# Signs and own strips stored contiguously in DRAM, loads cut in halves, residual lines laid out later

**Profile.** One profiled execution on the slowest core, in us unless ns is written; L12 is line 12 of the kernel. 1 busy time (PEld: TensorE's weight loads), 2 busy tenths in 40 slices (PEclk: granted clock), 3 DMA queues, 4 the chain that ended last, 5 costly groups with the idle time before them and its releaser, 6 DMA issues. The chain is left out here.

```text
span 2808.7 us, 52402 instructions; the slowest of 8 cores (2784.4 to 2808.7 us)
## 1 busy us (share of the span) xinstructions
PE 2531.6 (90%) x20244; PEld 1276.2 (45%) x20244; DVE 1503.6 (54%) x2527; ACT 1336.6 (48%) x1721; POOL 922.4 (33%) x1280
## 2 busy tenths in 40 slices
PE   1889889999999979999856199999999999999969
PEld 0334358888888746666511033333333333333322
DVE  7154316767666632222133366676666777777742
ACT  2144322222221110000012199999999999999920
POOL 1111111111111000000032266666666666666631
PEclk9999999999999989999978599999999999999989
DMA  7889851012111579889289800101000111111121
GB/s 209 267 283 310 288 172 38 30 44 68 35 36 34 166 201 231 238 229 244 83 197 169 135 18 26 26 25 27 26 26 25 34 35 35 40 36 36 32 62 44
DMA packets 183407, 299.11 MB, mean 106 GB/s; under 512 B 52420, under 2 KB 142680, under 8 KB 168280
## 3 DMA queue, kind: packets, MB, share of 16 engines
q1 hardware_dynamic: 133208, 242.10, 30.4%
q10 hardware_dynamic: 41216, 23.55, 4.7%
q0 software_dynamic: 8736, 30.11, 3.8%
HBM read 247.97 MB, written 45.63 MB: 105 GB/s over the span
## 5 line engine op out<-in xcount | busy, mean ns | idle before, releaser
L1791 ACT ACTIVATE smp_away<-smp_t 128x1024 int32<-128x1024 f32 (+1 forms) x1056 | 1008.1, 1012 | 63.2 <-PE smp_t L1700 44.1
L1802 DVE SCALAR_TENSOR_TENSOR smp_picked<-smp_away,smp_line 128x512 f32<-128x512 int32 x1024 | 658.0, 684 | 320.4 <-PE smp_line L1734 314.2
L1901 POOL TENSOR_SCALAR smp_near<-smp_away 128x512 f32<-128x512 int32 (+1 forms) x1056 | 673.3, 640 | 390.2 <-ACT smp_away L1791 370.2
L1734 PE MATMUL smp_line<-smp_near,ready_image 64*64 64x512 f32 (+1 forms) x4352 | 545.8, 576 | 1.6 <-DVE smp_picked L1802 0.5
L1696 PE MATMUL smp_t<-ready_coords,ready_spread 64*64 64x512 bf16 x2048 | 406.1, 390 | 59.3 <-PEq L37 57.5
L1700 PE MATMUL smp_t<-ready_coords,ready_spread 64*64 64x512 bf16 x2048 | 401.9, 390 | 0.0
L1755 PE MATMUL smp_value_ps<-smp_picked,ready_fold 128*32 128x256 f32 x4096 | 327.2, 391 | 0.8 <-DVE smp_picked L1802 0.8
L651 PE MATMUL att_proj<-feats_coarse,att_w_coarse 128*128 128x512 f32 x768 | 306.1, 399 | 8.3 <-POOL att_w_fine L876 8.3
L653 PE MATMUL att_proj<-feats_fine,att_w_coarse 128*128 128x512 f32 x768 | 300.2, 391 | 0.0
L652 PE MATMUL att_proj<-feats_coarse,att_w_fine 128*128 128x512 f32 x768 | 299.9, 390 | 0.0
L1696 PEld LDWEIGHTS smp_t<-ready_coords,ready_spread 64*64 64x64 bf16 x2048 | 112.8, 105 | 397.8 <-issue 203.9
(11 more groups left out here) (205 smaller groups left out, 2405.9 us busy)
## 6 DMA issues: line engine op xcount, KB each, us to landing
fr_slots<-in_Wv_w_dram SPq DMA_DIRECT2D x64, 1024.0 KB, 7.2
late_rows<-in_Wout_w_dram SPq DMA_DIRECT2D x32, 2048.0 KB, 14.6
planes<-off_out ACTq DMA_DIRECT2D x8, 1536.0 KB, 21.3
ready_coords<-planes SPq DMA_DIRECT2D x256, 48.0 KB
attended<-exp_lines ACTq DMA_DIRECT2D x32, 264.0 KB, 21.8
off_x_in<-attended SPq DMA_DIRECT2D x8, 1056.0 KB
w_ring<-in_pool_pixels_dram SPq DMA_DIRECT2D x16, 512.0 KB, 5.3
fr_x<-in_tokens_dram POOLq DMA_DIRECT2D x16, 512.0 KB, 10.0
```

Of the source, the lines that this page charges most:

```text
L1734: last = pe.matmul(line[half * SIDE:(half + 1) * SIDE, 0:n], image[slot][i * SIDE:(i + 1) * SIDE, :], rhs, start=True, stop=True)
L1791: act.activation(away[step % AWAY_RING][:, :, 0:n], t_ps[s][:, :, 0:n], ACT.Abs, scale=ONE).then_inc(away_done, 1)
L1802: dve.scalar_tensor_tensor(to, by, ONE, line, ALU.subtract, ALU.mult).then_inc(picked_done, 1)
L1901: pool.tensor_scalar(near[w % X_RING][:, 0:n], away[step % AWAY_RING][:, 0, 0:n], -1.0 / ONE, 1.0, ALU.mult, ALU.add).then_inc(weight_done, 1)
```

**Timings so far.**

| what | value |
|---|---|
| time, median of 3 runs | 2806.99 us (lowest 2804.18) |
| profiled execution: its time / span of the slowest core | 2810.47 us / 2808.7 us |
| offset stage in it, first load issue to first matmul of the sampling loop | 1412.79 to 1611.53 us |
| DMA share and rate, 1440 to 1500 us | 0.85, 207 GB/s |
| DMA share and rate, 1500 to 1570 us | 1.18, 149 GB/s |
| DMA share and rate, 1570 to 1600 us | 0.54, 149 GB/s |
| TensorE (PE) busy, 1440 to 1500, 1500 to 1570, 1570 to 1600 us | 44.21, 34.91, 0.00 us |
| sampling loop, 2000 to 2400 us: PE busy, clock, DMA share | 399.59 us, 1.00, 0.12 |
| stores of signs `sides<-off_out`, 24 of them in 1500 to 1640 us | 64.0 KB each, 13.3 us from issue to landing |
| stores of own strips `own<-off_strip`, 4 in all | 561.0 KB each, 36.0 us from issue to landing |

**Computes.**

```python
off = conv(x, W_ref, 3x3, "SAME") + b_ref        # 8 fields of 4 offsets, 2 axes, on each core
offs = concatenate([off, zeros, 2.0 - off])      # 9 places per channel
coords = offs + base                             # rows and columns of the samples
samp = grid_sample_zeros(x, coords[..., 0], coords[..., 1])
scr = samp.transpose(3, 4, 0, 1, 2).reshape(B, Hh, Ww, Cc, KE)
out = einsum("bhwck,ck->bhwc", scr, W_ws) + b_ws
return out.transpose(0, 3, 1, 2) + x
```

**Modification.** The signs go to a tensor with the phase ahead of the pixels, so that a row of a store is one run of 1024 bf16 (2,048 bytes) where it was 16 runs of 64; the load of signs, `side_of`, now takes runs of 64 elements where it took runs of 256. `own` has the phase ahead of its lines, so that a strip is stored in one run of 17 (or 16) lines of 66 floats, where every line was a run by itself. The lines that serve as residual are copied from `own` to a new tensor `residual` in row order, by four DMAs from DRAM to DRAM in pair 2 of the loop. The group loads of the offset stage are cut into one pair of DMAs for each unit, with a semaphore each.

```diff
-        x_loaded = [sem(f"x_loaded{s}") for s in range(IN_SLOTS)]
+        x_loaded = [[sem(f"x_loaded{s}{u}") for u in range(UNITS)] for s in range(IN_SLOTS)]
...
-                since(sp, conv_done, (g - IN_SLOTS + 1) * UNITS)
-                sp.dma_start(x_in[s][0:PHASES * CH].rearrange("p b g w -> p b (g w)"),
-                             attended[b:b + IMAGES, :, :, 0:16, :].rearrange("b r c g w -> (r c) b (g w)")
-                             ).then_inc(x_loaded[s], 16)
...
+                for u in range(UNITS):
+                    lines, below = (slice(u * ROWS_OF_UNIT + d, (u + 1) * ROWS_OF_UNIT + d) for d in (0, 1))
+
+                    since(sp, conv_done, (g - IN_SLOTS) * UNITS + u + 1)
+                    sp.dma_start(x_in[s][0:PHASES * CH, :, lines, :].rearrange("p b g w -> p b (g w)"),
+                                 attended[b:b + IMAGES, :, :, lines, :].rearrange("b r c g w -> (r c) b (g w)")
+                                 ).then_inc(x_loaded[s][u], 16)
...
                     for r in range(PHASES):
-                        sp.dma_start(own[:, r:PHASE_ROWS * PHASES:PHASES, :],
-                                     strip[r][:].rearrange("p (g w) -> p g w", w=PAD)).then_inc(own_stored, 16)
+                        skip = 0 if r else 1
+                        sp.dma_start(own[:, (r - 1) % PHASES, 0:PHASE_ROWS - skip].rearrange("i g w -> i (g w)"),
+                                     strip[r][:, skip * PAD:]).then_inc(own_stored, 16)
...
-                if u == 0:
-                    pe.wait_ge(x_loaded[s], (g // IN_SLOTS + 1) * 32)
+                pe.wait_ge(x_loaded[s][u], (g // IN_SLOTS + 1) * 32)
...
                 for r in range(PHASES):
-                    act.dma_start(sides[b:b + IMAGES].rearrange("b f (g r w) -> r (b f) g w", r=PHASES, w=SIDE)[r],
-                                   out[s][r:FULL:PHASES, SIDES, :].rearrange("p (g w) -> p g w", w=SIDE)
-                                   ).then_inc(stored[s], 16)
+                    act.dma_start(signs[b:b + IMAGES, :, r].rearrange("b c m x -> (b c) m x"), out[s][r:FULL:PHASES, SIDES, :]
+                                  ).then_inc(stored[s], 16)
...
-        return [(self.image[q % 2][i * SIDE:(i + 1) * SIDE, :], own[q * PAIR + i, 1:1 + SIDE, 1:1 + SIDE]) for i in range(PAIR)]
+        return [(self.image[q % 2][i * SIDE:(i + 1) * SIDE, :], own[q * PAIR + i, :, 0:SIDE // PHASES, 1:1 + SIDE]
+                 .rearrange("r g w -> g r w")) for i in range(PAIR)]
...
-        fields = sides[b, c * FIELD:(c + 1) * FIELD, :].rearrange(
-            "b m (k h s e x) -> b s e m k h x", h=2, s=2, e=2, x=COLS // 2)
-        return [(self.side[r * QUARTER + 8 * s:r * QUARTER + 8 * s + 8, :].rearrange("p (h x) -> p h x", h=2), fields[r // 2, s, r % 2])
+        fields = signs[b, c].rearrange("b r m (k h s e w) -> b s e (m k h) r w", h=2, s=2, e=2, w=SIDE)
+        return [(self.side[r * QUARTER + 8 * s:r * QUARTER + 8 * s + 8, :], fields[r // 2, s, r % 2])
                 for r in range(GROUP) for s in range(2)]
...
             def body(q, slot, before, after, unit):
+                if q == LAY_AT:
+                    for r in range(PHASES):
+                        sp.dma_start(residual[:, r:SIDE:PHASES, :], own[OWN_IMAGES:, r, 0:SIDE // PHASES, :]
+                                     ).then_inc(residual_laid, 16)
                 if unit is not None:
+                    sp.wait_ge(residual_laid, PHASES * 16)
...
-    sides = dram("sides", (BATCH, FIELDS, PIX), BF16)
+    signs = dram("signs", (BATCH, OWN_CH, PHASES, FIELD, PIX // PHASES), BF16)
...
-    own = dram("own", (OWN_IMAGES + OWN_ROWS, PHASE_ROWS * PHASES, PAD))
+    own = dram("own", (OWN_IMAGES + OWN_ROWS, PHASES, PHASE_ROWS, PAD))
+    residual = dram("residual", (OWN_ROWS, SIDE, PAD))
```

More of the change, by code:

```diff
@@ L1142, with offset_planes @@
 BAND_ROWS = PHASES + TAPS - 1
-def offset_planes(nc, attended, w_ref, b_ref, first_row, own_rows, own, planes, sides, ready, ins):
+def offset_planes(nc, attended, w_ref, b_ref, first_row, own_rows, own, planes, signs, ready, ins):
     with ExitStack() as ctx:
@@ L1203, in load @@
                 s, b = g % IN_SLOTS, g * IMAGES
-                since(sp, conv_done, (g - IN_SLOTS + 1) * UNITS)
-                sp.dma_start(x_in[s][0:PHASES * CH].rearrange("p b g w -> p b (g w)"),
-                             attended[b:b + IMAGES, :, :, 0:16, :].rearrange("b r c g w -> (r c) b (g w)")
-                             ).then_inc(x_loaded[s], 16)
-                sp.dma_start(x_in[s][PHASES * CH:K].rearrange("p b g w -> p b (g w)"),
-                             attended[b:b + IMAGES, 0:BAND_ROWS - PHASES, :, 1:17, :].rearrange("b r c g w -> (r c) b (g w)")
-                             ).then_inc(x_loaded[s], 16)
+                for u in range(UNITS):
[4 more added lines that the diff above has]
+                                 ).then_inc(x_loaded[s][u], 16)
+                    sp.dma_start(x_in[s][PHASES * CH:K, :, lines, :].rearrange("p b g w -> p b (g w)"),
+                                 attended[b:b + IMAGES, 0:BAND_ROWS - PHASES, :, below, :].rearrange("b r c g w -> (r c) b (g w)")
+                                 ).then_inc(x_loaded[s][u], 16)
             for axis in range(2):
@@ L1234, in _ @@
                     sp.wait_ge(stored[0], STORES)
-                    for to, src in ready.of_pair(0, own, planes, sides):
+                    for to, src in ready.of_pair(0, own, planes, signs):
                         sp.dma_start(to, src).then_inc(ready_loaded, 16)
@@ L1438, in edges_of, with side_of, of_pair @@
                 for row, first in ((0, PARTS), (XROW, 0)) for part in range(PARTS)]
-    def side_of(self, q, sides):
+    def side_of(self, q, signs):
         b, c = images(q)
-        fields = sides[b, c * FIELD:(c + 1) * FIELD, :].rearrange(
-            "b m (k h s e x) -> b s e m k h x", h=2, s=2, e=2, x=COLS // 2)
-        return [(self.side[r * QUARTER + 8 * s:r * QUARTER + 8 * s + 8, :].rearrange("p (h x) -> p h x", h=2), fields[r // 2, s, r % 2])
+        fields = signs[b, c].rearrange("b r m (k h s e w) -> b s e (m k h) r w", h=2, s=2, e=2, w=SIDE)
+        return [(self.side[r * QUARTER + 8 * s:r * QUARTER + 8 * s + 8, :], fields[r // 2, s, r % 2])
                 for r in range(GROUP) for s in range(2)]
-    def of_pair(self, q, own, planes, sides):
+    def of_pair(self, q, own, planes, signs):
         coords = [load for m in range(FIELD) for load in self.coords_of(q, m, planes)]
-        return [*coords, *self.edges_of(q, planes), *self.image_of(q, own), *self.side_of(q, sides)]
+        return [*coords, *self.edges_of(q, planes), *self.image_of(q, own), *self.side_of(q, signs)]
     def loads(self, ins):
@@ L1466, with sample_and_weigh @@
 PICK_SCALE = -1.0 / ONE
-def sample_and_weigh(nc, own, planes, sides, samples, ready):
+def sample_and_weigh(nc, own, residual, planes, signs, samples, ready):
     with ExitStack() as ctx:
@@ L1542, in sample_and_weigh @@
         split_done = sem("split_done")
+        residual_laid = sem("residual_laid")
+        LAY_AT = 2
         off_stored, rest_stored = sem("off_stored"), sem("rest_stored")
@@ L1632, in load_unit @@
                 sp.dma_start(x_in[s][:].rearrange("p r w -> p (r w)"),
-                             own[OWN_IMAGES + u // UNITS * CH:OWN_IMAGES + (u // UNITS + 1) * CH,
-                                 1 + u % UNITS * UNIT_ROWS:1 + (u % UNITS + 1) * UNIT_ROWS, :]
+                             residual[u // UNITS * CH:(u // UNITS + 1) * CH, u % UNITS * UNIT_ROWS:(u % UNITS + 1) * UNIT_ROWS, :]
                              .rearrange("c (t r) w -> t c (r w)", r=TWO)).then_inc(x_loaded[s], 16)
             def body(q, slot, before, after, unit):
+                if q == LAY_AT:
+                    for r in range(PHASES):
+                        sp.dma_start(residual[:, r:SIDE:PHASES, :], own[OWN_IMAGES:, r, 0:SIDE // PHASES, :]
+                                     ).then_inc(residual_laid, 16)
                 if unit is not None:
+                    sp.wait_ge(residual_laid, PHASES * 16)
                     since(sp, y_done, unit - 1)
@@ L1652, in body @@
                         store(q - 1)
-                        load(ready.side_of(q, sides), side_loaded)
+                        load(ready.side_of(q, signs), side_loaded)
                     if after:
@@ L1965, in phase_lane, with finish_images @@
     return r % 2 * (ROW_PHASES // 2 * CH) + r // 2 * CH
-def finish_images(nc, own, samples, ready, out, y_stored):
+def finish_images(nc, residual, samples, ready, out, y_stored):
     with ExitStack() as ctx:
@@ L2038, in _ @@
                 sp.dma_start(x_in[s][:].rearrange("p r w -> p (r w)"),
-                             own[OWN_IMAGES + i * CH:OWN_IMAGES + (i + 1) * CH,
-                                 1 + u % UNITS * UNIT_ROWS:1 + (u % UNITS + 1) * UNIT_ROWS, :]
```

(12 more changed lines are left out.)

**Outcome.** New time over old: 0.9844, so faster.

| | before | after |
|---|---|---|
| median of the runs, disturbed ones left out | 2806.99 us | 2765.31 us |
| ratio to before | | 0.9844, 95% interval 0.9833 to 0.9855 |
| profiled execution: its time / span of the slowest core | 2810.47 / 2808.7 us | 2764.70 / 2762.9 us |
| offset stage, mean of 8 cores | 193.3 us | 148.0 us |
| sampling loop and finish, mean of 8 cores | 1197.9 us | 1201.7 us |

Some executions of every kernel fall into a slower state in which the cores of one die show a lower clock; they are left out here, in the table and in the ratio. The stage is taken on each core from SyncE's first load issue in it to the first matmul of the sampling loop, the rest from there to the core's end. The stage gave back 45.3 us, the loop took 3.8 us more: 41.5 us net on a mean core, 45.8 us between the slowest cores.

A forecast was written before the change was run, and what follows sets the result against it. The prediction took the offset stage to be bound by DMAs and their issuing queues, not arithmetic. About 70 us off the stage, all on the path, with 1 us allowed for the residual copy, gave 2,738 us, range 2,712 to 2,762.

The forecast's parts named there:

- Cutting the loads of a group in halves: At the start of the offset stage, halved first loads were to let TensorE start about 4 us earlier.
- ScalarE's cycle of "about 12 us, 9 of work and waits and 3 of issue": In the offset stage, ScalarE's time per group of four images was to fall to about 12 us.
- head and tail: Parts of the offset stage outside the group cycles, included in the forecast of about 125 to 130 us for eight groups.
- The DMA term: Offset stage's DMA time: 174 us falling to some 105, about 35 us of engine time each from sign and own packets.
- the two terms: Offset stage: ScalarE's group cycles giving 125 to 130 us, and DMA time falling to some 105; stage loss about 70 us.
- The copy of the residual lines: In the sampling loop, its 4,096 packets may delay the coordinates of one pair; allowed 1 us.
- The four times finer sign loads: In the sampling loop, four times as many sign-load packets were to hide behind TensorE, busy 319.69 of 320 us.

**Why the forecast of 2,738 us was too fast.**

**What was right.** The main cause of the measured outcome is the one forecast: small packets went out of the offset stage, and the engines that issue DMAs stopped being held in them. ScalarE spent 82.8 us of the stage issuing sign stores before and 31.4 us after; SyncE spent 28 to 41 us issuing the own stores before and 2.0 to 3.2 us after; the offset stage fell from 193.3 to 148.0 us on the mean of the cores. With the sign layout alone put back it took 169.4 us, with the own layout alone put back 180.8 us. The two work side by side: the stage ends when both ScalarE's chain and SyncE's chain have ended, and the later one counts. So both layouts had to change for the gain, and neither run alone shows its size. Before, ScalarE's chain was the last, some 18 us behind SyncE's. The own packets cost most there, it seems, by lengthening the issue of the sign stores: that took 82.8 us before and 60.3 us with own contiguous, the loads in halves and the sign stores as before. Cutting the loads of a group in halves was forecast to start TensorE 4 us earlier. It started 5.5 us earlier, the first sign activation 4.6 us earlier, and with the loads put back whole the stage was 5.2 us longer.

**The step that failed: ScalarE's cycle of "about 12 us, 9 of work and waits and 3 of issue".** The forecast built the new stage as eight groups at 12 us with head and tail, 125 to 130 us. Head and tail came out as implied: 18.1 and 28.9 us, less the one group that the tail holds, are 33 us, where the forecast left 29 to 34. But a cycle took 14.4 us: from the first to the eighth group's first activation it was 101.0 us where seven cycles of 12 are 84. The first cycle, which has no store yet, took 13.4 us. The 9 us of work and waits were right for the other six, 9.2 us from a group's first activation to a plane store in the timelines. Two things were missed in these six.

- Issue was too small a term. It took 4.1 us a cycle, 3.7 for the four sign stores and 0.4 for the plane store, 24.7 us where six times 3 are 18. The forecast took it that four stores get cheap when their packets are few. On the slowest cores they cost 4.67 us near the end of the stage with 32 packets each, against 4.85 us there with 512 each, and 2.4 to 5.5 us in all. What the layout took away was above all the time in which the issue was held up, up to 18.9 us a set; near the end of the stage, where nothing had held it up, it took away next to nothing.
- Waits for DMAs ahead of a group's first activation had no place in the 9 and the 3 and took 8.0 us over the six cycles. 4.6 us of them are TensorE's wait for a load, nearly all in the third cycle, which took 14.8 to 21.6 us, as the load of its group stands behind 35 loads of constants. 2.9 us are the wait for older stores of the same slot. With the loads of constants spread over five groups TensorE's waits for loads fell from 10.6 to 2.6 us, but ScalarE waited for its slot's stores instead, 7.5 us, and the stage was 149.7 us.

That the issue in ScalarE's queue is on the path is shown by moving the sign stores of five groups to SyncE's queue, three groups later, and nothing else: the stage fell from 148.0 to 139.5 us, 136.1 to 142.6 on the 8 cores against 144.2 to 151.8, with the same bytes in the same DMA engines. The kernel's median was 2751.48 us, on an occasion on which the kernel before ran a little faster too: the ratio of 0.9824 (0.9791 to 0.9858) does not by itself tell it from the 0.9844 of the kernel after. Of the 19 us of issue that went, some 9 us came back as waits for loads and stores. The Trainium skill, "DMA: Bandwidth & Descriptors", Issuing engines are not separate DMA queues, says that DMAs issued from several engines run on the same 16 DMA engines, so that spreading them saves only the time in which a sequencer issues them, "which is usually small relative to the DMA itself". The first half fits this run. The second fits a single store of before, 1.2 us of issue apiece near the end of the stage and 13.3 us from issue to landing. But small beside the transfer was not small for this stage: the issue of sign stores took 31 of 148 us of the engine that set the pace, and moving 18.6 us of it off gave 8.5 us.

**The DMA term was too large as well.** 70 us of the 16 engines' time were to go, 174 to 105; the queues of SyncE and ScalarE fell by 57 us, 170 to 113. (The 174 us leave out the last 11 us of the stage: the DMA share of 0.90 over 198.7 us makes 179 us, and after it is 0.81 of 149.9, 121 us.) That this miss is not what made the stage longer is argued, from 121 us that do not fill 150, and no run shows it alone. The forecast had the two terms agree on a loss of about 70 us, and 45.3 us were lost.

**The loop.** The copy of the residual lines was given 1 us and cost 3.8 on the mean of the cores, 1201.7 us against 1197.9. With the own layout put back, and with it the copy gone, the loop took 1197.9 us on the four cores read, which have 1199.9 after the change. On the slowest core SyncE issues the copy for 8.5 us and its DMAs land 15.8 us after their issue (median of four); the loads and the sample stores of pair 2 go out behind it, and VectorE waits 5.1 us for a sample store, which leaves TensorE idle for 3.0 us. The timeline and the waits between 1600 and 1720 us of the kernel after show it; the columns of the waits are engine, line, whom it waited for, us in total, times, longest:

```profile
1633.24 8.54 SPq L1643 DMA_DIRECT2D residual<-own  x4
...
DVE smp_centre_v L1822 <- DMA samples<-smp_value: 5.1, 1, 5.1
PE smp_line L1742 <- DVE smp_picked L1810: 3.0, 1, 3.0
```

The forecast had looked at the coordinate loads, for which nothing waits in this stretch, and not at the stores that share the queue and that VectorE waits for. The four times finer sign loads were rightly given nothing: TensorE is busy for 319.66 of 320 us beside them, and with the sign layout alone put back the loop took 1202.1 us, no less than 1201.7.

**The sum.** Forecast: 70 us less in the stage, 1 us more in the loop, 2,738 us. Measured, mean of the cores: 45.3 less, 3.8 more, 2,765 us.

**What to carry to other kernels.**

When an engine that computes also issues DMAs, its issue time is part of its cycle: look for rows in which nothing holds it up, and have a reason for whatever the forecast puts below them. Here such rows gave 4.85 us for four stores, the forecast less than 3, and the mean after the change was 3.9. Put a number on the waits of that engine for loads and for its own older stores as well. Before summing what two changed transfers give back, ask which chains end at the same barrier: each alone may give little, because the other chain still ends there. Small-packet work that is put off into a loop goes into a queue that the loop's own stores use, and the wait to look at is the one for those stores, not only the one for loads.

**What the runs showed of the hardware that was not expected.**

- The issue of four stores of 64 KB from ScalarE took 4.67 us with 32 packets of 2,048 bytes each and 4.85 us with 512 packets of 128 bytes each near the end of the stage, when no group load was left to issue. With the sign layout put back the 512-packet form took 17.7 us in the second cycle of one core, with a plane store, group loads and loads of constants on their way (SyncE's queue took 76.2% of the 16 engines from 1440 to 1470 us there). In the middle of the stage the 2,048-byte form fell to 2.4 to 2.6 us a set at its best, while the 512-packet form never took less than 4.8. The runs don't show why the same set costs 4.67 us at the end: with the own layout put back one core's last set took 2.47 us.
- Taking some 20,000 small packets out of 34.8 MB raised the mean rate of the stage from 175 to 232 GB/s on the slowest cores. With sign stores of five groups on SyncE's queue, three groups late, core 1 moved the same 34.8 MB in 137.7 us, 253 GB/s, where it took 149.9 us after the change, so 232 was no limit of the DMA engines or of memory.
